# Loops written out and semaphores that only count up, in a fused gated cross-attention kernel on one core

## The edit

All passes are written out step by step, with no hardware loop on any engine. Each semaphore is only counted up; a wait names the count that step `i` needs. All `sem_inc(..., -1)` are gone, and so are the separate signalling instructions: the signal stands on the instruction that makes the result. Passes A and B get semaphores of their own. Some waits move: on PE, waits that stood ahead of a group of matmuls stand at the second or third matmul of the group or between the groups, and `settle` at the end of each step remains only in the first and last steps. The work instructions and their order on each engine stay, but for a `drain` at the edge of pass A.

```diff
-            with engine.Fori(first, last - UNROLL + 1, UNROLL) as i:
-                for k in range(UNROLL):
-                    run(i + k, (first + k) % UNROLL, lambda off: True)
-                close()
+            for i in range(A_LO, A_ALONE):
+                step_of(run_a, i)
+                if i < 13:
+                    settle()
...
 # gpsimd, pass A
-                    mine(v_ins)
-                    settle()
-                    pool.sem_inc(v_made, 1)
-                    pool.sem_inc(slot_used, 1)
+                    nc.gpsimd.tensor_scalar(V[s][:, :, 0:DH], a_ctx[s].rearrange("p (h d) -> p h d", d=DH),
+                                            gate[:, 0:1], 0.0, ALU.mult, ALU.add).then_inc(a_v_made, 1)
...
 # scalar
-            def exp_settled(n):
-                act.wait_ge(scores, 1)
-                act.sem_inc(scores, -1)
-                nc.scalar.activation(a_probs[n], ..., ACT.Exp, scale=SCALE).then_inc(act_own, 1)
-            def probs_settled():
-                act.wait_ge(act_own, 1)
-                act.sem_inc(act_own, -1)
-                act.sem_inc(probs_made, 1)
+                    act.wait_ge(b_scores, 2 * (i - 2) + 2)
+                    exp_of(0).then_inc(b_probs_made, 1)
...
 # vector, pass A
-                    n_max = mine(max_pair_of(1, k % 2))
...
-                    settle(n_max)
-                    vec.sem_inc(max_read, 1)
-                    vec.sem_inc(max_made, 1)
+                    vec.wait_ge(a_max_scores, 2 * i + 2)
+                    max_of(1, k % 2).then_inc(a_max_made, 1)
...
 # tensor, pass A
-                    pe.wait_ge(max_read, 1)
-                    pe.sem_inc(max_read, -1)
-                if live(-2):
-                    pe.wait_ge(probs_made, 1)
-                fill(1, now, before, k % 2)
-                if live(-1):
-                    pe.wait_ge(shift_out, 1)
-                    pe.sem_inc(shift_out, -1)
-                if live(-3):
-                    pe.wait_ge(attn_read, 1)
-                    pe.sem_inc(attn_read, -1)
-                if live(-2):
-                    pe.wait_ge(v_made, 1)
-                    pe.sem_inc(v_made, -1)
-                    weigh_pair((k + 2) % RING, 1)
+                fill_a(i, 1, k, live)
+                if live(-2):
+                    if live(-3):
+                        pe.wait_ge(a_attn_normed, i - 2)
...
+                    for c in range(DC):
+                        for j in range(HG):
+                            if live(-1) and c == 0 and j == 1:
+                                pe.wait_ge(a_shift_out, i)
+                            weigh((k + 2) % RING, 1, c, j)
...
 # tensor, inside fill_a
+                if live(-2):
+                    if n == 1:
+                        pe.wait_ge(a_probs_made, 2 * (i - 2) + 1)
+                    elif live(0):
+                        pe.wait_ge(a_masked, i + 1)
+                    add_shift(n, k % 2, True)
...
+                        if c == 0 and n + 2 * i > 0:
+                            pe.wait_ge(a_max_made, 2 * i + n)
```

More of the change, by code:

```diff
@@ L191, in build @@
         tern_made = sem("tern_made")
+        bv_made = sem("bv_made")
+        bv_out = sem("bv_out")
         setup_done = sem("setup_done")
-        pass_ends = [sem(f"pass_end{n}") for n in range(3)]
+        pass_end = sem("pass_end")
         pool_own = sem("pool_own")
@@ L213, in build @@
[L213 to L226, removed]
@@ new lines, in build @@
+        a_stats_got = sem("a_stats_got")
+        a_norm = sem("a_norm")
+        a_xn_made = sem("a_xn_made")
+        a_in_Td = sem("a_in_Td")
+        a_in_out = sem("a_in_out")
+        a_masked = sem("a_masked")
+        a_v_made = sem("a_v_made")
+        a_max_scores = sem("a_max_scores")
+        a_max_made = sem("a_max_made")
+        a_shift_made = sem("a_shift_made")
+        a_shift_Td = sem("a_shift_Td")
+        a_shift_out = sem("a_shift_out")
+        a_scores = sem("a_scores")
@@ new lines, in build @@
+        a_probs_made = sem("a_probs_made")
+        a_attn_made = sem("a_attn_made")
+        a_attn_out = sem("a_attn_out")
+        a_attn_back = sem("a_attn_back")
+        a_attn_normed = sem("a_attn_normed")
+        a_x_added = sem("a_x_added")
+        a_fx_made = sem("a_fx_made")
+        a_ff_scaled = sem("a_ff_scaled")
+        a_grid_made = sem("a_grid_made")
+        a_grid_added = sem("a_grid_added")
+        a_fq_made = sem("a_fq_made")
+        a_fq_Td = sem("a_fq_Td")
+        a_fq_out = sem("a_fq_out")
@@ new lines, in build @@
+        a_fy_made = sem("a_fy_made")
+        a_y_out = sem("a_y_out")
+        a_y_used = sem("a_y_used")
+        b_primed = sem("b_primed")
+        b_stats = sem("b_stats")
+        b_stats_got = sem("b_stats_got")
+        b_n1_made = sem("b_n1_made")
+        b_n2_ready = sem("b_n2_ready")
+        b_n2_made = sem("b_n2_made")
+        b_n2_scaled = sem("b_n2_scaled")
+        b_n2_used = sem("b_n2_used")
+        b_xn_made = sem("b_xn_made")
+        b_in_Td = sem("b_in_Td")
+        b_in_out = sem("b_in_out")
@@ new lines, in build @@
+        b_qk_proj = sem("b_qk_proj")
+        b_qk_made = sem("b_qk_made")
+        b_masked = sem("b_masked")
+        b_mask_made = sem("b_mask_made")
+        b_v_proj = sem("b_v_proj")
+        b_v_out = sem("b_v_out")
+        b_max_seeded = sem("b_max_seeded")
+        b_max_scores = sem("b_max_scores")
+        b_max_made = sem("b_max_made")
+        b_shift_made = sem("b_shift_made")
+        b_shift_Td = sem("b_shift_Td")
+        b_shift_out = sem("b_shift_out")
+        b_exp_seeded = sem("b_exp_seeded")
@@ L270, in build @@
+        b_scores = sem("b_scores")
+        b_probs_made = sem("b_probs_made")
+        b_attn_made = sem("b_attn_made")
+        b_attn_out = sem("b_attn_out")
+        b_attn_back = sem("b_attn_back")
+        b_attn_normed = sem("b_attn_normed")
+        b_cn_Td = sem("b_cn_Td")
+        b_cn_out = sem("b_cn_out")
+        b_y_made = sem("b_y_made")
+        b_y_added = sem("b_y_added")
         scale_in = sem("scale_in")
         scale_all = sem("scale_all")
-        x_done = sem("x_done")
@@ L289, in build @@
[L289 removed]
+        c_normed = sem("c_normed")
+        c_normed_v = sem("c_normed_v")
+        c_Td = sem("c_Td")
+        c_out = sem("c_out")
+        c_q_made = sem("c_q_made")
+        c_y_made = sem("c_y_made")
+        c_x_done = sem("c_x_done")
+        stored = [sem(f"stored{n}") for n in range(RING)]
+        A_LO, A_HI = -7, NB + 9
         A_ALONE = NB - 1
@@ new lines, in both_passes @@
+        def both_passes(run_a, run_b, settle=lambda: None):
+            for i in range(A_LO, A_ALONE):
+                step_of(run_a, i)
+                if i < 13:
+                    settle()
+            for i in range(A_ALONE, A_HI):
+                step_of(run_a, i)
+                settle()
+                step_of(run_b, i - AB)
+                settle()
+            for i in range(B_ALONE, B_HI):
+                step_of(run_b, i)
+                if i < 9 or i >= NB - 8:
+                    settle()
@@ L303, in xs, with steps_c @@
+        def steps_c(run, lo, hi):
+            for i in range(lo, hi):
+                run(i, i % RING, lambda off: 0 <= i + off < NB // 2)
         def xs(b):
-            if isinstance(b, int):
-                return X[:, b * D:(b + 1) * D]
-            return X[:, bass.ds(b * D, D)]
+            return X[:, b * D:(b + 1) * D]
         def xs2(b):
[L309 to L315, removed]
@@ L317, in build @@
-        x_view = X[:, :].rearrange("p (b n) -> p b n", n=D)
[L319 to L344, removed]
@@ L346, in build, with col, x_landed, ctx_landed @@
-        C_FIRST, C_LAST = 4, 4 + (NB // 2 - 8) // RING * RING
-        def col(t, b, w=1):
-            return t[:, b:b + 1] if isinstance(b, int) else t[:, bass.ds(b, 1)]
+            return X[:, b * D:(b + 2) * D]
+        x_view = X[:, :].rearrange("p (b n) -> p b n", n=D)
+        def col(t, b):
+            return t[:, b:b + 1]
+        def x_landed(b):
+            return x_in[b % UNROLL], 16 * (b // UNROLL + 1)
+        def ctx_landed(b, again):
+            return ctx_in[b % RING], 16 * (again * NB // RING + b // RING + 1)
@@ L353, in _, with ctx_T_landed, upto, a_stats_by @@
+        def ctx_T_landed(b):
+            return ctx_T_out[b % RING], 16 * (b // RING + 1)
+        def upto(n):
+            return min(max(n, 0), NB)
+        def a_stats_by(i):
+            return 2 * upto(i + 6) + 2 * upto(i - 2)
+        def b_stats_by(i):
+            return 2 * upto(i - 4) + 2 * upto(i + 8)
+        def mask_landed(b):
+            return mask_in[b % 2], 16 * (b // 2 + 1)
         @block.sync
@@ L387, in step_a @@
+                    sp.dma_start(out_d[:, i, :], U[k % RING][:, DC:2 * DC, :].rearrange("p c t -> p (c t)"))\
                       .then_inc(ctx_T_out[k % RING], 16)
[L389 to L399, removed]
             def step_b(i, k, live):
                 if live(4):
```

(181 more changed lines are left out.)

700 lines of the change are left out of this document (230 added, 470 removed).

## The computation

```python
x = x + tanh(g_xattn[0]) * attention16(layernorm(x), ctx, ctx)                    # pass A
x = x + tanh(g_ffn[0]) * (fp8(bf16(layernorm(x))) @ fp8(kernel) + bias)           # pass A
x = x + tanh(g_xattn[1]) * (masked_attention16(layernorm(x) @ Wq.T + bq,
        ctx @ Wk.T + bk, ctx @ Wv.T + bv, mask) @ Wo.T + bo)                      # pass B
xn = layernorm(x) * gamma + beta
x = x + tanh(g_ffn[1]) * (quantize(xn, max(abs(xn))) @ ternary(W).T)              # pass B, then C
```

## Baseline

| what | value |
|---|---|
| median of three runs | 2161.66 us |
| the profiled execution's span | 2160.4 us |
| PE busy | 1939.2 us (90%), 23712 matmuls and as many weight loads |
| DVE, ACT, POOL busy | 1806.1 us (84%), 1650.1 us (76%), 1337.8 us (62%) |
| instructions in all | 72530 |
| instruction queues q8 and q14 | 0.70 MB and 0.27 MB |
| pass A, 300 to 750 us | 77 steps, 5.84 us each (450 / 77) |
| pass B, 1000 to 1640 us | 70 steps, 9.14 us each (640 / 70) |

### Profiler output for the unedited kernel

The page is one execution under the profiler, slowest core; times in us unless marked ns, Lnnn a source line. Parts: engine busy times, 40 slices in busy tenths (PEclk is TensorE's granted clock), DMA queues, the critical chain, the costliest instruction groups (busy, mean ns, idle before and its releaser), DMA issues. The chain is left out here.

```text
span 2160.4 us, 72530 instructions
## 1 busy us (share of the span) xinstructions
PE 1939.2 (90%) x23712; PEld 1392.2 (64%) x23712; DVE 1806.1 (84%) x3446; ACT 1650.1 (76%) x2631; POOL 1337.8 (62%) x2676
## 2 busy tenths in 40 slices
PE   3898888989889986999999999999999999999757
PEld 2666666666666664666666666666666666666445
DVE  4689999999999987888888888888888888888379
ACT  1788888888888884777777777777777777777479
POOL 2688888888888874455555555555555555555300
PEclk9999999999999998999999999999999999999689
DMA  2222222222222210000000000000000000000035
GB/s 79 68 70 66 66 66 66 69 67 66 68 66 66 67 41 15 24 22 21 22 22 22 22 22 20 20 22 22 22 22 22 20 20 22 22 22 15 1 122 189
DMA packets 113868, 95.20 MB, mean 44 GB/s; under 512 B 13440, under 2 KB 113792, under 8 KB 113792
## 3 DMA queue, kind: packets, MB, share of 16 engines
q1 hardware_dynamic: 113792, 94.23, 14.2%
HBM read 60.63 MB, written 33.55 MB: 44 GB/s over the span
## 5 line engine op out<-in xcount | busy, mean ns | idle before, releaser
L892 DVE TENSOR_REDUCE a_nmax<-bank_max 128x8 f32<-128x1024 f32 x512 | 623.0, 1217 | 92.1 <-DVEq L891 91.0
L1174 PE MATMUL bank_exp<-UM,U 32*128 32x256 f32 x4096 | 558.6, 390 | 3.4 <-PEq L1325 3.4
L687 ACT ACTIVATE probs<-bank_exp 128x1024 f32<-128x1024 f32 x256 | 262.3, 1025 | 274.5 <-ACTq L686 274.5
L1189 PE MATMUL bank_o<-probs,V 128*17 128x128 f32 x8192 | 326.4, 276 | 102.4 <-PEq L1185 95.7
L1174 PEld LDWEIGHTS bank_exp<-UM,U 32*128 32x128 f32 x4096 | 373.5, 185 | 6.4 <-issue 5.5
L1189 PEld LDWEIGHTS bank_o<-probs,V 128*17 128x17 f32 x8192 | 192.1, 96 | 258.2 <-issue 257.3
L985 DVE CAST bank_max<-mask_b 128x1024 f32<-128x1024 bf16 x256 | 314.3, 1228 | 23.0
L610 ACT ACTIVATE probs<-bank_exp 128x1024 f32<-128x1024 f32 x256 | 262.4, 1025 | 61.0 <-ACTq L609 45.8
L1167 PE MATMUL bank_max<-UM,U 32*128 32x256 f32 x2048 | 294.9, 405 | 4.7 <-PEq L1200 2.6
L1167 PE MATMUL bank_max<-UM 32*128 32x256 f32 x2048 | 290.2, 400 | 9.1 <-PEq L1279 6.0
L680 ACT ACTIVATE bank_exp<-sh_T 128x1024 f32<-128x1024 bf16 x256 | 264.0, 1031 | 0.6 <-ACTq L693 0.4
(11 more groups left out here) (170 smaller groups left out, 4625.2 us busy)
## 6 DMA issues: line engine op xcount, KB each, us to landing
X<-in_x SPq DMA_DIRECT2D x128, 128.0 KB, 2.1
ctx<-in_ctx SPq DMA_DIRECT2D x128, 128.0 KB, 2.0
out_y<-U SPq DMA_DIRECT2D x128, 128.0 KB, 1.7
ctx<-out_y SPq DMA_DIRECT2D x128, 128.0 KB, 2.0
out_y<-X SPq DMA_DIRECT2D x64, 256.0 KB, 2.1
mask_i<-in_mask_BxSxS_ik SPq DMA_DIRECT2D x128, 64.0 KB, 1.7
X<-in_L_xattn_Wq SPq DMA_DIRECT2D x1, 256.0 KB, 2.8
X<-in_L_xattn_Wk SPq DMA_DIRECT2D x1, 256.0 KB, 3.3
```

The costliest lines, as they stand in the source:

```text
L687: nc.scalar.activation(a_probs[n], exp_pair[:, :, :, :].rearrange("p i h t -> p (i h) t"), ACT.Exp, scale=SCALE).then_inc(act_own, 1)
L892: return v.tensor_reduce(a_nmax[:, k2, n * H // 2:(n + 1) * H // 2], max_pair[:, :, :, :].rearrange("p i h t -> p (i h) t"), axis=AX.X, op ...
L1174: last = mm(exp_pair[:, r % 2, 2 * c:2 * c + 2, :], before[0][32 * r:32 * r + 32, c, :], before[1][32 * r:32 * r + 32, c, :, :], start=Fal ...
L1189: last = mm(bank_o[32 * j:32 * j + VW, (2 * c + n) * P:(2 * c + n + 1) * P], V[k4][:, 8 * c + 2 * r + e, :], a_probs[n][:, r % 2 * HG + 2 ...
```

## Forecast, written ahead of the run

The prediction took pass A as bound by a chain through PE, DVE and ACT, pass B by PE, pass C by DVE and ACT. 2161.7 - 45 - 20 gave about 2097 us; it predicted 2098 us, range 2050 to 2150 us.

## Timing with the edit

| | kernel before | kernel after |
|---|---|---|
| median | 2161.57 us | 2068.64 us |
| lowest to highest | 2160.32 to 2164.04 us | 2066.63 to 2070.72 us |
| profiled execution, span | 2160.4 us | 2068.9 us |
| instructions | 72530 | 57567 |

The account below looks back on a forecast made before the run.

Parts of the forecast that it names:

- pass A: Pass of 5.84 us a step with no engine full; 0.35 us saved in each of 128 steps, 45 us.
- pass B: Pass limited by PE; half of its visible wait and a little more returned, 0.15 x 128 = 20 us.
- pass C: Pass with DVE and ACT busy 39.99 and 40.00 of 40 us; waits off their path, so no gain.
- three or four hand-overs: In pass A, wait, decrement and signal instructions between engines; taking them out saves 0.3 to 0.4 us a step.
- a chain through PE, DVE and ACT: In pass A, scores, maximum (1.22 us), scores again, exponential (1.02 us) and weighing (0.63 us) set the step.
- the one wait that the view of PE showed: In pass B, PE's wait once a step, 19.3 us over 70 steps, 0.28 us each; half should come back.
- the places behind the exponential: In pass B, signalling the exponential directly and fewer waits before the weighing; with earlier weight loads, 0.15 us a step.
- ACT's 142.4 us of waits in pass B: ACT's waits in pass B, taken as slack while PE is the limit.
- The loops and the code: Loop turns show no idle time worth counting; code fetched anew is priced near zero, from 496 against 500 matmuls.
- The stall of 0.5 us a step: Fetch stalls in long straight code, 256 steps, outweigh the 65 us gain: about 2225 us; chance of slower 0.16.

## Review

### Why the prediction was right in direction and low in size

The kernel became 93 us faster, 2161.57 to 2068.64 us, because semaphore instructions between the end of a result and the start of its reader went away. The forecast was 2098 us with a range of 2050 to 2150 us and a gain of 65 us: 45 us in pass A, 20 us in pass B, none in pass C. The mechanism was the right one; nearly all of the miss of 29 us is pass B.

**The main cause: the count-downs.** A count-down is the `sem_inc(..., -1)` behind a wait. With the loops only written out the kernel took 2163.64 us. With rising counts in place of count-downs on PE as well it took 2130.04 us, and with them on all engines 2087.30 us. So 76.3 of the 95.0 us between the written-out kernel and the one after are count-downs, 33.6 us on PE and 42.7 us on the others. The remaining 18.7 us are relays (signals that are instructions of their own), places of waits and the dropped waits at the ends of eight steps. Putting single parts back into the kernel after, the relay of the exponentials in pass B cost 7.0 us and gathering PE's waits ahead of its groups cost 22.1 us; these overlap and don't add up to 18.7. The dropped waits and the relays of pass A were not tried by themselves. The start of the first addition of an attention result in pass B parts the profiled executions in two:

| kernel | up to the first addition (setup, pass A, overlap) | from first to last (pass B) |
|---|---|---|
| written out | 876.9 us | 1172.4 us |
| rising counts on PE too | 857.4 us | 1159.7 us |
| rising counts on all engines | 839.1 us | 1133.8 us |
| after | 827.9 us | 1129.8 us |

**How one instruction comes to cost time.** A wait followed by a count-down stands at the count-down, so the matmul behind it can only be taken up when that has run. With the wait at the matmul itself, PE's second weighing in pass B started 0.056 us behind the end of the exponential that it needs (mean of some 60 steps); with one semaphore instruction between, 0.145 us. The Trainium skill, in "Perfetto Trace Analysis", section "Tensor Engine Instruction (MATMUL, LD_WEIGHTS)", has an instruction decoded and pushed into a wait queue before its semaphores are satisfied; by that rule the matmul is ready when the signal comes, and the short 0.056 us of the trace agree. The queue itself shows in no trace here.

**Pass A: forecast 45 us, measured 45.7 us.** That is up to the first addition in pass B, setup and overlap included. Step for step the mean fell by 0.31 us, which makes 40 us of it, at the lower end of the 0.3 to 0.4 us that the prediction gave three or four hand-overs. That the sum fits so closely is partly luck: even steps gained 0.46 us and odd ones 0.16 us, and no run took the hand-overs one by one. The prediction said that a chain through PE, DVE and ACT sets the step. Moving four matmuls into PE's idle time left the mean step at 5.60 us (5.59 us in the kernel after), which supports it, though a copy on ACT moved with them.

**Pass B: forecast 20 us, measured 44.3 us.** This is the term that was mis-sized. The prediction took about half of the one wait that the view of PE showed, 0.28 us a step. In fact the stretch from PE's last transposes to its second weighing fell by 0.310 us, from 0.659 to 0.349 us, and nothing else in the step changed, so more went than the whole visible wait. Means over some 60 steps of each kernel show where:

| kernel | start of first weighing to start of exponential | end of exponential to second weighing |
|---|---|---|
| before | 0.196 us | 0.274 us |
| written out | 0.204 us | 0.274 us |
| rising counts on PE too | 0.192 us | 0.182 us |
| rising counts on all engines | 0.109 us | 0.100 us |
| after | 0.106 us | 0.056 us |
| after, count-downs put back on ACT, DVE and GpSimd | 0.199 us | 0.056 us |
| after, relay of the exponentials put back | 0.102 us | 0.100 us |

PE's own count-down was worth 0.09 us. The count-down on ACT ahead of the exponential was worth 0.09 us. Behind the exponential, the other engines' count-downs were worth 0.08 us; the one inside ACT's relay stands there, but it was not taken out by itself. The relay that was then left was worth 0.045 us, and it alone brings back what the kernel with rising counts on all engines lacked here, so the places of PE's waits gave nothing in this stretch. The prediction had the places behind the exponential and priced them too low, 0.15 us against 0.22 us. The one ahead of the exponential it missed: ACT's 142.4 us of waits in pass B were read as slack. But the wait for the scores is a link of the way from scores over the exponential to weighing, at whose end PE, the full engine, stands idle, and a count-down on ACT before the exponential delays PE just as one on PE does. In the kernel after, PE counts as busy for 600.00 of 600 us in pass B, and it still starts its second weighing right behind the exponential: a busy share can hide such a wait.

**Pass C: forecast nothing, measured 1.5 us with the end of pass B.** DVE and ACT were full there and stayed so (40.00 of 40 us each).

**The loops and the code: priced at zero, rightly.** The prediction argued that the written-out steps at the start of pass A ran as many matmuls as looped ones (496 against 500 in 35 us). Written out alone, the kernel took 2163.64 us, 1.0011 of before with 1.0001 to 1.0020, though the instruction queues moved 4.40 MB instead of 0.97 MB. The stall of 0.5 us a step, which the prediction named as the way to end slower at 2225 us, didn't show.

### What to carry to other kernels

Look for hops in which a full engine waits for a result, and take every instruction out of both ends: the wait at the consuming instruction itself, the signal on the producing one, several waits of a group spread over its first instructions. Price each such instruction by itself, and not as a share of the wait that a view shows. An engine with plenty of idle time can hold such a link all the same, so ask of each wait who waits at the end of its chain. Rising counts let this be done where the steps are written out, and here the writing out itself cost at most 0.2%.

### What the runs showed of the hardware

- A semaphore instruction between a released wait and PE's matmul cost 0.075 us when there was one; the second and third cost 0.17 us each (2068.64, 2078.27 and 2121.89 us with none, one and three in 128 steps). In the traces the weighing started 0.056, 0.145 and 0.458 us behind the end of the exponential. That it doesn't grow evenly was not expected and isn't explained.
- Two waits with count-downs at the second and third matmul of a group of sixteen lengthened it from 0.562 to 0.871 us, 0.15 us each; waits alone at the same matmuls left it at 0.562 us.
